# Splitting expert weights on VectorE instead of GpSimd, and a router whose weights stand in TensorE

## The edit

VectorE makes the low parts of the weights, between its other work in the first three chunks, at places fixed by `weights_by`; GpSimd is left with the scatters and gathers. The router has its 16 columns of weights standing in TensorE while x moves, 512 tokens in a matmul, six matmuls instead of 24. The logits come out as 16 x 512, ScalarE copies them out of PSUM, and TensorE turns them by four transposes after the first gate of the chunk. For the fourth chunk the turning and what follows it come one pair later.

```diff
+        def weights_by(k):
+            return min(SPLITS, k + 4 if T > 3 else (4, 5, 6, 8, 10, 11)[min(k, 5)])
...
             @block.gpsimd
-                for n in range(T + 3):
-                    split_lo(n)
-                scatter(0)
-                for n in range(T + 3, SPLITS):
-                    split_lo(n)
-                for c in range(1, B):
+                for c in range(B):
                     scatter(c)
...
             @block.tensor
                 def router(c):
...
-                    for q in range(TT):
-                        t = slice(q * P, (q + 1) * P)
-                        for kt in range(KT):
-                            ins = split3(pe, psr(c)[:, q], x_hi[c % 2][:, kt, t], x_lo[c % 2][:, kt, t], rw_hi[:, kt],
-                                         rw_lo[:, kt], start=(q == 0 and kt == 0), stop=(kt == KT - 1), skip=True)
-                    ins.then_inc(logits_made, 1)
+                    for kt in range(KT):
+                        ins = split3(pe, router_bank(c)[0:RC], rw_hi[:, kt], rw_lo[:, kt], x_hi[c % 2][:, kt],
+                                     x_lo[c % 2][:, kt], start=(kt == 0), stop=(kt == KT - 1))
+                    ins.then_inc(logits_made, 1)
+
+                def turn_logits(c):
+                    pe.wait_ge(logits_held, c + 1)
                     for q in range(TT):
+                        ins = pe.transpose(psr(c)[:, q], logits[:, q * P:(q + 1) * P], sh.ident[0:RC, 0:RC])
+                    ins.then_inc(logits_turned, 1)
...
                         gate(k)
+                        if t == 0:
+                            turn_logits(c)
                         up(k)
...
             @block.scalar
+                def hold_logits(c):
+                    act.wait_ge(logits_made, c + 1)
+                    act.activation(logits[:], router_bank(c)[0:RC], ACT.Copy).then_inc(logits_held, 1)
+
                 def router_exps(c):
-                    act.wait_ge(logits_made, c + 1)
+                    act.wait_ge(logits_turned, c + 1)
...
+                    hold_logits(c)
+                    ln.root(act, c + 1)
                     router_exps(c)
-                    ln.root(act, c + 1)
...
             @block.vector
+                def weights_lo(n0, n1):
+                    for n in range(n0, n1):
+                        w = ws_lo[:, n] if n < T else wr_lo[:, n - T]
+                        hi = ws_hi[:, n] if n < T else wr_hi[:, n - T]
+                        dve.wait_ge(w_hi_made, n + 1)
+                        dve.tensor_tensor(w, raw[:, n % RING, 0:width(n)], hi.bitcast(F32),
+                                          ALU.subtract).then_inc(w_split, 1)
...
+                weights_lo(0, 1)
...
                         if t == 0:
                             ln.stats(dve, c + 1, c + 1)
+                            if c == 0:
+                                weights_lo(1, 2)
+                                split = 2
                             scores(c)
                             choose(c)
+                            if c == 0:
+                                weights_lo(2, 3)
+                                split = 3
                         hidden(k)
                         split_hid(k)
+                        if k > 0:
+                            weights_lo(split, weights_by(k - 1))
+                            split = weights_by(k - 1)
```

More of the change, by code:

```diff
@@ L203, in ffn_phase @@
         lg = sb("lg", [P, TT, RC], F32)
+        logits = sb("logits", [RC, S], F32)
         sig = sb("sig", [P, TT, E], F32)
@@ L277, in ffn_phase @@
         logits_made = sem("logits_made")
+        logits_held = sem("logits_held")
+        logits_turned = sem("logits_turned")
         logits_kept = sem("logits_kept")
@@ L385, in _ @@
             def _(pool):
[L386 to L391, removed]
                 def scatter(c):
@@ L582, in _ @@
                         router(B - 1)
-                    if i == 3:
+                    if i == 1:
+                        turn_logits(B - 1)
+                    if i == 4:
                         rank_rows(B - 1)
@@ L658, in _ @@
                             ln.split_hi(act, sh.bank, c + 1, t - 1)
[L659 to L662, removed]
+                        weights_hi(split, weights_by(k))
+                        split = weights_by(k)
                 for i in range(2 * PAIRS + 3):
@@ L689, in _ @@
                     if i == 1:
+                        hold_logits(B - 1)
+                    if i == 2:
                         act.preload_act_table_set(EXP_SET)
@@ L867, in _ @@
                         ln.split_lo(dve, sh.bank, 0, kt)
+                weights_lo(0, 1)
+                if first:
                     dve.wait_ge(x_loaded, 16 * (B - 1))
+                split = 1
                 for c in range(B - 1):
@@ L907, in _ @@
                         address_results(0)
-                    if i == 1:
+                    if i == 2:
                         scores(B - 1)
-                    if i == 2:
+                    if i == 3:
                         choose(B - 1)
-                    if i == 4:
+                    if i == 5:
                         weigh(B - 1)
                         address(B - 1)
-                    if i == 5:
+                    if i == 6:
                         make_table(1)
-                    if i == 6:
+                    if i == 7:
                         address_results(1)
```

## The program it belongs to

```python
def _L0_ffn_ref(hidden_states, gate_w, shared_wg, shared_wu, shared_wd, exp_wg, exp_wu, exp_wd):
    xf = hidden_states.reshape(T, D)
    scores = jax.nn.sigmoid(xf @ gate_w.T)
    topk_w, topk_idx = jax.lax.top_k(scores, TOP_K)
    ...
    shared_out = jax.nn.silu(xf @ shared_wg.T) * (xf @ shared_wu.T) @ shared_wd.T
    h = jax.nn.silu(jnp.einsum('td,efd->etf', xf, exp_wg)) * jnp.einsum('td,efd->etf', xf, exp_wu)
    all_out = jnp.einsum('etf,edf->etd', h, exp_wd)
    picked = all_out[topk_idx, jnp.arange(T)[:, None]]
    routed_out = (topk_w[..., None] * picked).sum(axis=1)
    return (shared_out + routed_out).reshape(B, S, D)

x = x + 0.5 * _L0_ffn_ref(_layernorm(x, axis=-1), ...)
```

## The kernel as it stood

| What | Value |
|---|---|
| Time, median of 3 (lowest to highest) | 1773.77 us (1771.46 to 1783.92) |
| Profiled execution: its own time / its span | 1770.31 us / 1768.5 us |
| TensorE matmuls, busy | 1461.8 us (83%) |
| VectorE, busy | 1006.1 us (57%) |
| ScalarE, busy | 759.0 us (43%) |
| GpSimd, busy | 474.4 us (27%) |
| GpSimd, low parts of routed weights (L390), number and mean | 32 of 2797 ns |
| Matmul of 512 columns with a shared weight, mean (L68, pair_b) | 448 ns |
| Mean granted TensorE clock | 0.892 of full speed |

### Its profile

The page is one execution under the profiler, slowest core; times in us unless marked ns, Lnnn a source line. Parts: engine busy times, 40 slices in busy tenths (PEclk is TensorE's granted clock), DMA queues, the critical chain, the costliest instruction groups (busy, mean ns, idle before and its releaser), DMA issues. The chain is left out here.

```text
span 1768.5 us, 27807 instructions
## 1 busy us (share of the span) xinstructions
PE 1461.8 (83%) x8620; PEld 1086.7 (61%) x8620; DVE 1006.1 (57%) x2570; ACT 759.0 (43%) x1423; POOL 474.4 (27%) x378
## 2 busy tenths in 40 slices
PE   4589975899999866998669989679999998689997
PEld 3479963444444556987567889543434334578996
DVE  4756455555554176645665645567766752665554
ACT  2334431445454433444333444216555664433442
POOL 1541332310110244232355112402101101541133
PEclk9779996889998777999788999769999998989999
DMA  5234526325130132453332353255042201322443
GB/s 184 84 105 144 168 82 125 55 25 73 28 48 2 52 113 73 140 173 97 103 119 74 107 155 117 84 72 75 13 62 37 38 2 55 123 70 68 161 148 119
DMA packets 107418, 157.77 MB, mean 89 GB/s; under 512 B 17232, under 2 KB 77920, under 8 KB 107280
## 3 DMA queue, kind: packets, MB, share of 16 engines
q1 hardware_dynamic: 93008, 121.90, 27.7%
q0 software_dynamic: 14272, 34.10, 6.1%
HBM read 75.59 MB, written 54.53 MB: 74 GB/s over the span
## 5 line engine op out<-in xcount | busy, mean ns | idle before, releaser
L1418 ACT ACTIVATE a_probs<-pair_b 128x512 f32<-128x512 f32 (+3 forms) x512 | 234.4, 514 | 168.3 <-PE pair_b L1248 98.5
L1241 PE MATMUL pair_b<-a_q_stack,a_k_stack 64*128 64x512 f32 (+3 forms) x512 | 190.4, 447 | 23.5 <-DMA a_q_stack<-a_max_lo 12.7
L410 POOL DMA_INDIRECT f_arena<-sorted_y,f_y_idx x128 | 124.9, 975 | 308.8 <-issue 184.7
L398 POOL DMA_INDIRECT sorted_x<-rows,f_idx x128 | 128.2, 1002 | 178.7 <-DVE f_idx L770 143.3
L1171 POOL TENSOR_TENSOR a_context<-a_heads,a_rden 128x512 f32<-128x512 f32 x32 | 40.9, 1277 | 499.2 <-ACT a_rden L1432 499.2
L1228 PE MATMUL pair_a<-a_k_stack,a_q_stack 62*128 62x512 f32 (+3 forms) x334 | 148.0, 474 | 17.0 <-DVEq L1490 11.8
L68 PE MATMUL pair_a<-f_ws_hi,f_hid_hi 128*128 128x256 f32 x288 | 92.3, 320 | 75.9 <-DVE x L837 29.9
L634 ACT ACTIVATE f_hid_hi<-f_hid 128x512 fp32r<-128x512 f32 x72 | 45.5, 632 | 239.3 <-DVE f_hid L819 239.3
L68 PE MATMUL pair_b<-f_wr_hi,f_xt_hi 128*128 x384 | 135.5, 353 | 0.0
L1262 PE MATMUL bank<-a_probs,a_v_one 128*32 128x512 f32 (+3 forms) x1024 | 126.4, 569 | 5.3 <-ACT a_heads L1425 5.3
L68 PE MATMUL pair_b<-x_hi,f_ws_hi 128*128 128x512 f32 x288 | 128.9, 448 | 0.0
(11 more groups left out here) (242 smaller groups left out, 3728.0 us busy)
## 6 DMA issues: line engine op xcount, KB each, us to landing
f_arena<-sorted_x SPq DMA_DIRECT2D x192, 128.0 KB, 2.1
sorted_y<-f_hid SPq DMA_DIRECT2D x96, 256.0 KB, 2.2
f_arena<-in_routed SPq DMA_DIRECT2D x32, 608.0 KB, 3.8
sorted_x<-zero SPq DMA_DIRECT2D x64, 128.0 KB, 1.7
a_q_stack<-a_qk_hi SPq DMA_DIRECT2D x64, 128.0 KB, 4.2
a_k_stack<-a_qk_hi SPq DMA_DIRECT2D x64, 128.0 KB, 5.4
f_arena<-in_shared SPq DMA_DIRECT2D x18, 384.0 KB, 3.5
a_q_stack<-a_qk_lo SPq DMA_DIRECT2D x32, 128.0 KB, 5.1
```

Of the source, the lines that this page charges most:

```text
L398: pool.indirect_dma_start(out=sh.sorted_x[k // HB], out_offset=bass.IndirectOffsetOnAxis(ap=idx[:, s, k:k + 1], axis=0), in_=sh.rows[:, c ...
L410: pool.indirect_dma_start(out=got[:, k % GOT, s], out_offset=None, in_=sh.sorted_y[h], in_offset=bass.IndirectOffsetOnAxis(ap=y_idx[:, s, ...
L1241: ins = pe.matmul(ps_scores[n % RING][:, lo:S], stack[1][rows, b % 2, 2 * g + pair, k * P:(k + 1) * P], stack[0][rows, b % 2, 2 * g + pair ...
L1418: act.activation(probs[:, u % PROBS, half, lo:S], ps_scores[n % RING][:, lo:S], ACT.Exp, scale=float(HD) ** -0.5).then_inc(b_taken, 1)
```

## A guess before measuring

TensorE was taken to bound most of the kernel, VectorE's loop the shared-expert stage opening each expert block. Gains of 10 + 16 + 8 = 34 us at best, taken as 28 us, gave 1746 us, range 1722 to 1772.

## On the chip

Change in run time: -3.0%.

| | Before | After |
|---|---|---|
| Time, median | 1772.62 us (4 runs, 1770.27 to 1783.92) | 1722.59 us (4 runs, 1719.89 to 1725.31) |
| Ratio after to before, 95% interval | | 0.9703 (0.9673 to 0.9734) |
| Profiled execution: its own time / its span | 1770.31 / 1768.5 us | 1719.89 / 1718.1 us |

The change made the kernel 2.97% faster. The prediction had 1746 us, half of this gain, and its range ended at 1722; the ratio applied to 1773.77 us is 1721.1 us.

The account below looks back on a forecast made before the run.

Parts of the forecast that it names:

- The stage and the mechanism: Opening stage of each expert block: VectorE's loop sets the pace, GpSimd's splits stretch VectorE's operations, waits for scatters mostly go.
- The rival that TensorE's shorter router is the cause: Opening stages; set up after the prediction, for the router-alone run: that kernel then takes 1740 us or less; no chance given.
- the prediction's own way to end slower: VectorE's loop limits throughout, stretching comes from GpSimd's indirect transfers: about 20 us more, 1794 us; slower given 0.11.
- The step that failed: Three-tile blocks: work added to VectorE about cancels the stretching; scatter waits and some idle time leave 5 us each.
- about 15 us of stretching: First block: six VectorE operations stretched beside GpSimd's splits lose about 15 us.
- 5 us of scatter waits and idle time: Three-tile blocks: scatter waits and some idle time leave a gain of 5 us each.
- 16 us of splits on VectorE: Three-tile block: splits of about 1.6 us (1216 columns) and 1.0 us (768 columns) cost VectorE 16 us together.
- The six-tile blocks: About 5 us of stretching each; most of 19 us added VectorE work falls into idle time; gain 8 us each.
- The discount: Whole kernel: the terms sum to 34 us at best; 28 us taken, giving 1746 us.
- The router: Start of each chunk: TensorE gains one to two us, nothing where VectorE's loop is the limit; 2 us counted per block.
- The scatter queue: Scatter stood behind six to nine splits on GpSimd; normalise waited 2.99 us; with GpSimd free such waits mostly go.

## Review

### Why the prediction had the direction right and the size too small

**The main cause.** GpSimd's splits held VectorE up: certain small operations of VectorE that began beside a split stood until it was done, 51 us above their usual durations in the four opening stages, where VectorE's loop sets the pace. This was shown by cutting GpSimd's splits to 8 columns in the kernel before, which leaves out most of the low parts and changes neither VectorE's work nor the amount of TensorE's. VectorE's busy time in these stages then fell by 50.8 us, its waits for scatters from 28.5 to 10.3 us, the stages became 74.4 us shorter, and the kernel took 1701.53 us, where the kernel before took 1779.28 us. Moving the splits to VectorE in place of cutting them gave 1730.96 us: net, 29 of the 78 us come back as work on VectorE. The new router, which alone gave 0.31%, makes up the rest of the change: the ratios of the two parts, 0.9734 and 0.9969, multiply to the change's own 0.9703.

**The stage and the mechanism were right.** The prediction said that VectorE's loop sets the pace in the opening of each expert block, that GpSimd's splits stretch VectorE's operations, and that the waits for scatters go. The opening stages gave 49.4 of the 50.4 us of the span. The rival that TensorE's shorter router is the cause fell: with the new router alone TensorE was busy 25 us less in these stages, and they took 462.0 us for 456.8 before. So did the prediction's own way to end slower, that the stretching belongs to GpSimd's indirect transfers: these stayed, and held time in the changed kernel is at most 0.3 us a stage.

**The step that failed: what the work on VectorE costs in a three-tile block.** For these blocks (three tiles of the shared expert) the prediction set about 15 us of stretching and 5 us of scatter waits and idle time against 16 us of splits on VectorE, charged in full, and was left with 5 us. The 20 us were about right: with GpSimd's splits cut to 8 columns the two stages became 20.0 and 22.5 us shorter. The price was not: with the splits moved to VectorE they were only 9.6 and 9.7 us longer than that, so 10.3 and 12.7 us were left. Part of the difference is the size of a split, 1.417 us and not the 1.6 us scaled up from 512 columns, which makes 14.2 us for a block. Another is that the last 1.9 and 1.0 us of scatter waits go as well. The remaining 3 us or so a block no run separates.

**The six-tile blocks: a near hit made of two misses.** For the blocks with six tiles the prediction counted 8 us, of which 5 us were an estimate of the stretching, and gave the scatter waits no price of their own. The trace of before has 9.9 and 10.2 us of held time and 8.4 us of scatter waits in each. It was right that most of the 17 us of added work hides there: with VectorE's own splits cut to 8 columns in the changed kernel these stages lost 5.8 and 4.4 us. The splits alone gave 14.5 and 16.3 us, and the new router, counted as a gain of 2 us, took 3.4 and 3.8 us back. That the sum of 10 us for such a block came near the measured 11.1 and 12.5 us is luck. For a three-tile block the sum was 7 us, and 12.1 and 13.7 us were measured.

**The discount.** The sum was 34 us "at best", and 28 us were taken, so 6 us of what was missed lie here. Nothing in the rows made 34 us a ceiling: the stretched operations had been listed for the first block only, and the rest was estimated low. The sum also had no term for TensorE's clock: with the splits moved alone the same 1768 matmuls of the stages took 328.5 us for 344.3 before, at a higher granted clock (0.80 for 0.71 in the second block). The share of this in the gain isn't separated. With the new router alone, 25 us less of TensorE's time in these stages bought nothing, which speaks against a large one.

**The router.** Counted at 2 us a block, 8 us in all; alone it gave 0.31% (0.11 to 0.50%), 5.5 us of 1779.28. The total is near, the place isn't: beside the moved splits it took 1.7 and 0.9 us from the three-tile stages and added 3.4 and 3.8 us to the six-tile ones, where TensorE's waits for the adding of the shared result rose from 15.8 to 24.8 us. Its logits now pass a copy on ScalarE, and wait for the first gate before they are turned; that this delays the adding is likely and not shown. Outside the stages the kernel with both parts is 12.3 us shorter than the one with the splits alone, but the same work there differs by as much as 11 us between profiles, so where the router's gain comes from is open.

**The scatter queue.** With the scatters issued early and the splits left on GpSimd, the waits for scatters vanished and the time did not move (0.998, 0.9949 to 1.0011), as held time rose from 51 to 86.7 us. So the order on GpSimd alone was worth nothing. What late scatters would cost without held operations wasn't tried.

### What to carry to other kernels

Before work is left on GpSimd because it is idle there, look in VectorE's timeline for small operations that take microseconds and end with an operation of GpSimd: that time is counted as VectorE's busy time, and no wait shows it. Add it up over every stage as duration less the usual duration of the same line, and set against it only the part of the moved work that the receiving engine can't hide. When one wait is removed and the time stays, look for the operation that has grown in its stead.

### What the runs showed of the hardware

While GpSimd runs a TENSOR_TENSOR between SBUF tiles, a VectorE operation of four columns took 2.48 us in place of 0.17 us, while reductions and multiplications with one input in PSUM kept their usual time.

A VectorE operation can miss the moment between back-to-back operations of GpSimd: with three splits in a row from 896.40 us (scatters early), one of 32 columns, usually 0.19 us, took 7.90 us. It need not: in the kernel before, with two splits in a row from 79.25 us, a TENSOR_SCALAR that began at 79.45 us ended with the first of them, and the next one was held by the second:

```profile
79.25 5.52 POOL L390 TENSOR_TENSOR f_wr_lo<-f_arena,f_wr_hi 128x1216 fp32r<-128x1216 f32 x2 [8.68 <-ACT f_wr_hi L607]
79.45 2.63 DVE L768 TENSOR_SCALAR f_idx<-f_last_row 128x4 uint32<-128x4 f32 x1
82.18 2.61 DVE L770 TENSOR_SCALAR f_idx<-f_row_sum 128x4 uint32<-128x4 f32 x1
```

What decides between the two, no run shows.

The split of 128x1216 takes 1.417 us on VectorE and 2.797 us on GpSimd. In the three-tile stages the splits on GpSimd held VectorE for longer (15.2 and 15.8 us) than the work takes on VectorE itself (14.2 us); over all four stages they held it for 51 us, against 62.4 us of work.
